# Residual of a linear recurrence added by TensorE in PSUM instead of by VectorE

## What was changed

TensorE puts a sequence's residual into the two banks by one product with the identity for each block of 128 tokens (8 per sequence, float32), as the first product of each block, and adds the recurrence to it there. ScalarE copies the sums from the banks to `xres`. VectorE adds nothing; it waits for the copy. TensorE waits for `s_x1` (the residual of the sequence is complete) before it reads it. ScalarE's copy of sequence g stands right before `rows_of(1, g)`, thus behind `transposed` of the sequence two on from the iteration before.

```diff
+            def take_sum(g):
+
+                for c in range(2):
+                    act_e.wait_ge(s_cx, 2 * g + c + 1)
+                    ins = nc.scalar.copy(xres[:, g, 4 * c:4 * c + 4, :].rearrange("p t d -> p (t d)"), y_ps[c][:, :])
+                ins.then_inc(s_x2, 1)
...
                     for g in range(LATE):
+                        take_sum(g)
                         rows_of(1, g)
                         if g + 2 < BATCH:
                             normalise(number["lru", 0, g + 2])
...
                             transposed(number["lru", 0, g + 2])
+                    take_sum(LATE)
                 table_for(ACT.Silu, 1 + 2 * f)
...
-            def add_recurrence(g):
-                for c in range(2):
-                    dve.wait_ge(s_cx, 2 * g + c + 1)
-                    sl = xres[:, g, 4 * c:4 * c + 4, :].rearrange("p t d -> p (t d)")
-                    ins = V.tensor_tensor(sl, sl, y_ps[c][:, :], ALU.add)
-                ins.then_inc(s_x2, 1)
-                dve.wait_ge(s_x2, g + 1)
...
                         ffn = number["ffn", 1, g]
-                        add_recurrence(g)
+                        dve.wait_ge(s_x2, g + 1)
                         measure(ffn)
...
+                if from_tokens:
+                    pe.wait_ge(s_x1, g + 1)
                 if from_tokens and g > 0:
 
                     pe.wait_ge(s_x2, g)
...
                         if from_tokens:
+                            T.matmul(o, ident[:, :], xres[:, g, q * CHUNK + j, :], start=(j == 0), stop=False)
                             for i in range(j + 1):
                                 t = q * CHUNK + i
                                 T.matmul(o, xnt[:, g % 2, t * P:(t + 1) * P], k_lag[:, j - i, :],
-                                         start=(j == 0 and i == 0), stop=False)
+                                         start=False, stop=False)
```

## What the kernel has to compute

```python
x = x + 0.5 * ffn(layernorm(x))       # 8 experts, top 2 of a router, silu(h1) * h2, 128 -> 2*512 -> 128
x = x + lru(layernorm(x))
x = x + 0.5 * ffn(layernorm(x))

def lru(inputs):
    Lambda = exp(-exp(nu_log) + 1j * exp(theta_log))
    B_norm = (B_re + 1j * B_im) * exp(gamma_log)[:, None]
    Bu = einsum('ph,blh->blp', B_norm, inputs)
    _, xs = associative_scan(apply_step, (Ls, Bu), axis=1)   # xs[l] = Lambda * xs[l-1] + Bu[l]
    Cx = einsum('hp,blp->blh', C_re + 1j * C_im, xs).real
    return Cx + D * inputs
```

## The kernel as it stood

| | before |
|---|---|
| time, median of 3 | 521.06 us (520.83 to 522.83) |
| profiled execution | 520.11 us, span 518.4 us |
| TensorE matmul busy | 437.7 us, 84% |
| VectorE busy | 433.0 us, 84% |
| ScalarE busy | 362.6 us, 70% |
| GpSimd busy | 300.9 us, 58% |
| the stage of the change | about 231 us to 330 us of the span |

### One profiled run, no edit

The page is one execution under the profiler, slowest core; times in us unless marked ns, Lnnn a source line. Parts: engine busy times, 40 slices in busy tenths (PEclk is TensorE's granted clock), DMA queues, the critical chain, the costliest instruction groups (busy, mean ns, idle before and its releaser), DMA issues.

```text
span 518.4 us, 15532 instructions
## 1 busy us (share of the span) xinstructions
PE 437.7 (84%) x4664; PEld 390.6 (75%) x4664; DVE 433.0 (84%) x1393; ACT 362.6 (70%) x808; POOL 300.9 (58%) x307
## 2 busy tenths in 40 slices
PE   7663149999999999999897985799999999999930
PEld 3553039999999999985786975498889999999930
DVE  8888969889999998768999897689987777777771
ACT  3899158888888888875417653588778888888830
POOL 1177877777777655542000677767677776444460
PEclk9555569999999999999999999699999999999975
DMA  7433645534333322217000111643345554232266
GB/s 263 167 109 114 166 90 126 125 90 93 83 82 84 80 53 59 54 43 289 12 0 1 38 57 48 106 82 74 84 115 112 92 87 79 52 57 66 40 238 243
DMA packets 83328, 49.92 MB, mean 96 GB/s; under 512 B 70670, under 2 KB 73488, under 8 KB 83252
## 3 DMA queue, kind: packets, MB, share of 16 engines
q1 hardware_dynamic: 74164, 31.99, 26.1%
q0 software_dynamic: 9088, 16.94, 11.4%
HBM read 17.25 MB, written 23.24 MB: 78 GB/s over the span
## 4 chain that ended last, share of the span: by engine, by line
PE 59%; DVE 23%; ACT 6%; DMA 5%; issue 4%; SPq 0%; POOL 0%; DVEq 0%; ACTq 0%; POOLq 0%
PE bank L1416 12%; PE bank L1418 12%; PE bank L1417 12%; PE bank L1436 6%; PE bank L1437 6%; PE bank L1438 6%; DVE wst L1179 2%; DVE bn L768 2%; DVE xres L1063 2%; ACT xn L533 2%; PE bank L1387 2%; DMA y<-yout,meta 2%; PE bank L1430 1%; PE bank L1368 1%; DVE rows L804 1%
## 5 line engine op out<-in xcount | busy, mean ns | idle before, releaser
L488 POOL DMA_INDIRECT y<-yout,meta x156 | 162.4, 1041 | 96.4 <-ACT yout L641 54.5
L471 POOL DMA_INDIRECT rows<-rows,slot_i x128 | 136.5, 1066 | 107.8 <-DVE slot_i L864 69.2
L1179 DVE SCALAR_TENSOR_TENSOR wst<-bank,bias,wst 128x256 f32<-128x256 f32 x312 | 149.6, 481 | 47.6 <-ACT wst L623 46.2
L1416 PE MATMUL bank<-xt_t,w1h 128*128 128x256 f16 x624 | 172.0, 276 | 19.4 <-ACT bias L619 12.4
L623 ACT ACTIVATE wst<-bank,bias 128x256 f32<-128x256 f32 x312 | 146.9, 474 | 47.4 <-PE bank L1418 39.0
L1418 PE MATMUL bank<-xt_t,w1l 128*128 128x256 f16 x624 | 171.9, 275 | 0.0
L1417 PE MATMUL bank<-xt_t,w1h 128*128 128x256 f16 x624 | 171.9, 275 | 0.0
L1436 PE MATMUL bank<-w2h,wst 128*128 x624 | 120.6, 219 | 0.3
L1438 PE MATMUL bank<-w2h,wst 128*128 x624 | 120.1, 219 | 0.0
L1437 PE MATMUL bank<-w2l,wst 128*128 x624 | 120.0, 219 | 0.0
L1185 DVE TENSOR_TENSOR wst<-wst 128x512 f16<-128x512 f32 x156 | 107.7, 690 | 3.2 <-ACT wst L631 2.4
(11 more groups left out here) (230 smaller groups left out, 506.4 us busy)
## 6 DMA issues: line engine op xcount, KB each, us to landing
wst<-in_w_t SPq DMA_DIRECT2D x8, 512.0 KB, 5.2
yin<-y SPq DMA_DIRECT2D x8, 512.0 KB, 5.3
y<-yout,meta POOLq DMA_INDIRECT x156, 2.8
rows<-padrow SPq DMA_DIRECT2D x18, 130.0 KB
xres<-in_x SPq DMA_DIRECT2D x8, 256.0 KB, 4.6
wst<-in_w_t SPq DMA_DIRECT2D x8, 256.0 KB, 6.0
rows<-rows,slot_i POOLq DMA_INDIRECT x128, 2.5
wst<-y SPq DMA_DIRECT2D x4, 512.0 KB, 5.8
```

Source lines behind the costliest of these rows:

```text
L471: pool.indirect_dma_start(out=rows_dram[f], out_offset=bass.IndirectOffsetOnAxis(ap=slot_i[:, k, f, g, t:t + 1], axis=0), in_=rows[:, k, g ...
L488: pool.indirect_dma_start(out=y_dram[f], out_offset=bass.IndirectOffsetOnAxis(ap=meta_i[:, t % METAS, r, 0:1], axis=0), in_=yout[:, t % OU ...
L1179: V.scalar_tensor_tensor(act[:, j, :], up_bank(f, t, j)[:, SLOT:], bias[:, HB + j, t:t + 1], gate[:, j, :], ALU.add, ALU.mult).then_inc(s_ ...
L1416: T.matmul(o, w1h[:, bass.ds(at, P)], xt_t[:, t % STEP, 0, :], start=True, stop=False)
```

## On the chip

About level: a run takes 0.5% more time than it did.

The kernel with the change takes 524.35 us (median of 22 runs, 523.27 to 527.12); the kernel before, in runs beside it, 521.68 us (median of 22, 519.81 to 525.03). The ratio is 1.005 (95% interval 1.0036 to 1.0065): 0.5% slower, 2.7 us. The prediction was 522.7 us, with a range of 520.4 to 525.4 us. The time lies in the range, and the ratio on the border between the outcome that was given most (within 0.5%, 0.63) and slower by over 0.5% (0.30).

The account below looks back on a forecast made before the run. VectorE's order was taken to set the pace; -0.4 +1.3 +1.2 gave +2.1 us at the tile list, +0.8 us through the last normalisation. The likeliest end between, +1.6 us, gave 522.7 us, range 520.4 to 525.4 us.

Parts of the forecast that it names:

- The term that was mis-sized: TensorE, sequence 0: eight more products, about 0.9 us, push the recurrence's end from 271.4 to 272.3 us.
- +1.3 and +1.2 us: Sequences 1 and 2: loss left after VectorE's idle 0.85 and 1.01 us absorb part of the sum's 2.2 us delay.
- The lateness: Sequences 1 and 2: ScalarE copies behind the transposed tokens; sum in xres at 284.5 us at the earliest, 2.2 us later.
- Sequence 0 gained little: Sequence 0: VectorE gains from the dropped additions, but ScalarE's rows come little earlier; 0.4 us of gain left.
- The last addition's time: Sequence 3: VectorE's addition of 1.27 us at 323.38 us goes, helping only the last normalisation.
- the two delays: End of the stage: +2.1 us at the tile list, +0.8 us on the chain through the last normalisation.
- The rival's price: ScalarE's copy hides, up to 4 x 1.29 us go, time near 517 us; faster by over 0.5% had chance 0.07.

## Looking back

### Why the prediction was right in the outcome, and where its sum was wrong

**The main cause.** The change made the kernel 0.5% slower (2.7 us) because the eight float32 products with the identity add 1.79 us a sequence to TensorE, behind the inputs of the scan and ahead of the router's transposes, where TensorE's path sets the pace of sequences 1 and 2 (the time from VectorE's low part of the float16 rows of one sequence to that of the next). With the change a sequence took 20.15 and 20.17 us instead of 18.38 us, in two kernels that load the expert tiles in the same simpler way. Part of the 3.6 us of two sequences comes back where VectorE no longer makes the last addition. The same products, moved into TensorE's wait for ScalarE's copy of the transposed tokens, cost 3.95 us less than in the place behind it (520.65 against 524.60 us, the order on ScalarE being equal). In their profiled executions this was 1.04 us in a sequence in which TensorE's clock fell in both; about half of the products' time is hidden in the wait.

**The term that was mis-sized.** The prediction took the products at 8 x 4.63/40, about 0.9 us. Its row of TensorE before (40 matmul records in 4.63 us) counted 40 records for the 20 products of a sequence's part from tokens (1 + 2 + 3 + 4 in each of two banks), so a product is two records. It should have been 16 x 4.46/40 = 1.79 us, 4.46 us being the time from the start of the 40 records to the start of the next work, and this is what the trace after shows: 6.25 us instead of 4.46 us. The Trainium skill, FP8 and Floating Point Precision, section TensorE Precision Notes, says that true FP32 makes four passes through the array. By the page, 4 x 128 columns at 2.4 GHz are an estimate of 0.21 us for one product; the trace agrees in the time, with 0.22 us from the start of a product's two records to the start of the next; passes it doesn't show.

**The wrong engine was taken to bind.** The prediction said that in sequences 1 and 2 the loss comes from ScalarE, which copies the sum behind the transposed tokens, 2.2 us later than VectorE had it, less VectorE's idle 0.85 and 1.01 us: +1.3 and +1.2 us. The lateness is real: VectorE waited 3.33 us for the copy, and the sum stood in `xres` at 284.63 us, where 284.5 us had been forecast. But it runs beside TensorE's path, and there the prediction counted the products in sequence 0 only. At 0.9 us they would have stayed under ScalarE's 1.3 us; at their true 1.79 us they exceed it: VectorE, late as it was, still had 0.55 us to wait before the rows. The rows of sequence 1 came 1.78 us later than those of sequence 0 had shifted, and those of sequence 2 another 2.11 us. Two runs show which one binds. With VectorE copying the sums itself, so that nothing is late, a sequence took 20.40 and 20.48 us and the kernel 526.11 us, 2.0 us more than with ScalarE's copies. With ScalarE's two copies exchanged, the sum sooner and the transposed tokens later, a sequence took 21.13 us instead of 20.15. The lateness by itself can be estimated from the trace after: the round took 20.16 us, and VectorE was ready for its rows 0.55 us before it made them, so 19.6 us would have been enough for it, 1.2 us more than the 18.38 us of before. That is the predicted size; without the products it was not run.

**What held.** Sequence 0 gained little: its rows came 0.15 us sooner (276.17 against 275.96 us, less the 0.36 us by which the profiled execution was late already), where 0.4 us were forecast. The last addition's time did come back: between the tile list and the last normalisation the delay fell by 1.44 us, from 4.48 to 3.04 us. ScalarE's last normalisation in the kernel before:

```profile
329.46 3.19 ACT L533 ACTIVATE xn<-xres,shift,rstd 128x128 f32<-128x128 f32 x8 [4.83 <-DVE shift L793]
```

and with the change:

```profile
332.50 3.18 ACT L533 ACTIVATE xn<-xres,shift,rstd 128x128 f32<-128x128 f32 x8 [3.30 <-DVE shift L802]
```

**The sum in the profiled executions** is -0.15 us at sequence 0, +1.78 and +2.11 us at sequences 1 and 2, +0.4 us up to the tile list, -1.44 us at the last normalisation: +4.1 us at the tile list, where +2.1 was forecast, and +2.7 us at the last normalisation, where +0.8 was forecast. About 0.7 us of the +4.1 us (0.3 us in sequence 2 and the 0.4 us behind it) go with two falls of TensorE's clock that the profile after had and the profile before had not. Without such falls, by the profiles of the two kernels with the simpler loads, it is +3.4 and +2.1 us.

**Which of the two delays reaches the end is not shown.** The prediction put the time halfway between them. That the medians differ by 2.67 us and the last normalisations by 2.68 us is no proof, since the one holds the clock falls of many executions and the other those of two. The spans of the two profiled executions differ by 4.3 us, near the delay at the tile list. Of the timed executions of the two kernels with the simpler loads, those with a mean granted clock of at least 0.915 took 519.96, 520.23 and 521.38 us without the change and 523.26, 523.52 and 523.73 us with it: 3.0 us more on the average, between 2.1 and 3.4 us.

**Right, and partly by luck.** The forecast of +1.6 us had the direction right, but its +1.3 and +1.2 us for sequences 1 and 2 were the shorter one of two delays that run side by side. The time lies in the range because the longer one, which it had at half its size, was only 0.5 us a sequence longer. (The rival's price has a slip: 4 x 1.29 us off 521.06 us are 515.9 us, not 517 us. It didn't come about, and nothing rests on it.)

### What to carry to other kernels

Before work is moved to another engine, price it in that engine's records (count the records of a row against the products in the code) and place it in the engine's order where it waits anyway: the same 16 matmuls cost 1.8 us a sequence behind a wait, and in it they delayed what followed by some 0.9 us. A long wait that appears in the trace after a change need not be the cause: ask which engine is waited for at the point where the paths join, here ScalarE's rows, and behind them TensorE. Taking an addition off a busy engine is worth nothing in a round in which that engine then waits for the same result from another one; here it paid only at the last sequence, behind the rounds.

### What the runs showed of the hardware that was not expected

TensorE's granted clock fell to its lower level in the middle of unbroken work. Stretches of the kernel after (us, busy us and number of instructions of each engine, granted clock, DMA share, GB/s):

```profile
core 0: us, PE busy (x) PEld busy (x) DVE busy (x) ACT busy (x) POOL busy (x), PEclk, DMA share, GB/s
284.00:287.00 3.00, 3.00 (x15) 2.64 (x15) 2.29 (x16) 0.63 (x2) 0.00 (x0) 1.00 0.03 5
...
297.00:300.00 3.00, 3.00 (x16) 3.00 (x16) 2.69 (x11) 2.31 (x6) 2.25 (x3) 0.50 0.13 44
300.00:302.00 2.00, 2.00 (x18) 2.00 (x18) 1.32 (x8) 1.24 (x3) 1.70 (x2) 0.94 0.20 67
```

0.50 is 1.2 GHz, 1.00 is 2.4 GHz. TensorE had been busy from 283.71 us on, with one gap of 0.39 us. The products with the states, which run there, took 5.55 us instead of 4.02 us. It isn't the change's doing alone: the profile of the kernel without the change, with the simpler loads, had it too, at sequence 1 (6.43 us for the same products), the change with the same loads had it nowhere, and the kernel with the sum first and the second row last had it three times. Inside the loop over the sequences it fell in these products each time but one: in the kernel without the change it fell before them, in the router's logits (2.62 us instead of 1.92 us), and stood at 0.50 from 276 to 282 us. What it costs depends on what waits behind them: in the kernel after, the second sequence took 20.48 us where the change with the same loads took 20.17 us, 0.3 us more; in the kernel without the change the sequence with 6.43 us took 19.77 us instead of 18.38 us, 1.4 us more. Why the clock falls there stays open.

VectorE's copy of two banks into SBUF took 1.29 us, as long as the addition of two banks to SBUF that it stood for. The Trainium skill, VectorE: DVE Perf Modes, section Why PSUM operands drop a tier, says that an operand in PSUM caps float32 work at the plain rate; the trace agrees in that copy and addition take the same time, 1.29 us for two banks.
